# Attention layers on eight Trainium2 cores: one pipeline from the inverse transform to the new image, statistics taken on the row transform, powers on GpSimd

## The chip, the cores and the metric

One Trainium2 chip, eight cores. Each core runs the same program on its own slice: cores 0 to 3 take the first batch entry, 4 to 7 the second, and each owns 8 of the 32 images at the end. There is no exchange between cores. The metric is the device time of the slowest core in microseconds, the median over runs of the whole program.

## The reference

The program is four layers with residual additions, `x = x + layer(groupnorm(x))`, on x of shape 2 x 32 x 128 x 128. Layers 2 and 3 (an upsampled convolution and a spectral product) are outside the change. Layers 0 and 1 are attention layers of one form; the part that matters here begins after the attention output `p` is known in the Fourier domain:

```python
a  = inorm(p + xa)                       # xa: the normalised input image
an = inorm(a)
m  = fno_layer(an, m0, inner_norm, act=gelu)   # inorm(spectral_conv(an)) + skip * an (+ bias), then gelu
m  = fno_layer(m,  m1, inner_norm)             # inorm(spectral_conv(m)) + skip * m
x  = x + (inorm(m) + a)
```

`inorm` takes mean and variance over the 128 x 128 pixels of each image. `spectral_conv` is a 2D real Fourier transform, a product with 64 x 33 complex weights on the low modes, and the transform back. In layer 0 the norms have gains and biases.

## The kernel before

Everything is fp32. An image lies in SBUF as 128 rows (partitions) by 128 columns; the 32 images of a batch entry are worked in units of four (512 columns), so `NU` is 8 units, and the two filters after each other make `NM` = 16 passes. Engines run lists written out by hand, in order; every dependence is a semaphore wait at a place in such a list.

**Inverse transform** (PE lines 1011 to 1035). For each unit, matmuls L1018 (along y) to bank 4, a copy by ACT (L764), matmuls L1027 (along x) to bank 5, and DVE adds the skip image (L1325) and takes per-row statistics of the result (`bn_stats`, L395). After unit 3 and unit 7 a round for 16 images follows: `pe_mean` (L322) averages the rows' means over partitions by a matmul with a constant matrix, `dve_var_in` (L339 to L342) makes the rows' share of the variance, `pe_var` (L328) sums it, ACT takes the square root (`act_std`, L333, with its table load), DVE the reciprocal and the factors (`affine`, L358 to L363). `attention_factors` and `next_factors` do this for the norm of `a` and, from its variance alone, for that of `an`; the second needs a second root (L772). `an` then is scaled out by DVE (L400) into `FF`.

**The steps** (`for i in range(STEPS)` in each engine's list, 26 steps). Pass `i` of a unit: PE transforms along y (L1049), ACT copies the result and a negated half (L782, L783), PE transforms along x with two matmuls per image (L1062, L1063), DVE multiplies by the weights (L1413, L1414, 264 columns), POOL adds both products (L663), PE transforms back (L1074, copied by ACT L795; L1083, copied by ACT L810), DVE takes the statistics of the filtered image (L395). Each of these is one step behind the one before. For every second pass a round for 8 images follows (`round_of`: "first" for the filtered image, "second" for the final norm), in the order mean, variance, root on ACT, factors on DVE. DVE then scales the filtered image (L400, four instructions), adds the skip term (L1395), and in the first filter ACT applies gelu (L789). Gelu and root need different tables of ACT, so each change of function is an `ACT_TABLE_LOAD`. In the second filter DVE takes statistics again, and when the final factors are there ACT scales four images (L803) and POOL adds them to x (L670). DVE adds the attention output to x in steps 3 to 6 (`plus_attention`, L1356). The next group norm (`group_norm`, L373) waits for all of x.

The backpressure waits: PE's `gb` waits for DVE's use of the bank two passes back, `zc` for ACT's copy two passes back, `h` for the copy of the pass before. Banks are 0/4, 1/5, 2/6 in turns, and 3.

## Time and profile before

| | us |
|---|---|
| median of 3 runs | 1098.46 |
| lowest, highest | 1095.97, 1177.16 |
| the profiled execution | 1094.97 |
| its span on the slowest core (7) | 1093.2 |
| spans of the eight cores | 1082.9 to 1093.2 |
| PE matmul busy | 794.8 (73%) |
| DVE busy | 649.9 (59%) |
| POOL busy | 318.7 (29%) |
| ACT busy | 274.7 (25%) |

Read it so: busy time is the sum over an engine's instructions, with overlapping ones counted once; it is an average over stages with different limits. PE's is modelled at its end, since matmuls are pipelined. The granted clock is given as a share of 2.4 GHz; 0.50 is the lower of its two levels. The chain of work is followed back from the last instruction to what released it; its rows name what time was spent on where it mattered.

### The profile page before, as it was taken

The numbers are of one execution on the slowest core, as the hardware profiler recorded it, in microseconds if no ns is written. First come the engines' busy times: TensorE is split into PE (matmuls) and PEld (weight loads), VectorE is DVE, ScalarE is ACT, GpSimd is POOL, SyncE is SP. The second block draws the span as 40 slices with busy tenths as digits, with TensorE's granted clock in tenths as the row PEclk, the third lists the DMA queues.
The fourth block names the chain that finished last, engine by engine and source line by source line (L and its number), as shares of the span: only waits on it lengthen the run. The fifth ranks groups of instructions, "written<-read, shape, count | busy, mean of one in ns | idle before, by whom it ended". The sixth has DMA issues, their size and how long they took to land.

```text
span 1093.2 us, 20214 instructions; the slowest of 8 cores (1082.9 to 1093.2 us)
## 1 busy us (share of the span) xinstructions
PE 794.8 (73%) x8188; PEld 588.4 (54%) x8188; DVE 649.9 (59%) x1732; ACT 274.7 (25%) x597; POOL 318.7 (29%) x438
## 2 busy tenths in 40 slices
PE   0357899989995117789998998307499999379656
PEld 0354666679994116465667998302144434259644
DVE  3868588678778685758968878772011211613332
ACT  0012112223763203101222475311111111063000
POOL 5953268601111692317860111230000000310000
PEclk9988899979995559689998999557789999789878
DMA  7047211110000005421100000029731210035771
GB/s 202 0 94 107 52 31 48 49 43 1 1 1 1 0 0 114 86 52 34 49 20 1 1 2 1 0 65 237 165 86 48 58 38 1 1 79 113 154 142 28
DMA packets 84522, 60.30 MB, mean 55 GB/s; under 512 B 49032, under 2 KB 69676, under 8 KB 84300
## 3 DMA queue, kind: packets, MB, share of 16 engines
q1 hardware_dynamic: 84429, 59.01, 24.5%
q8 instruction: 65, 1.06, 0.4%
q14 instruction: 28, 0.23, 0.1%
HBM read 47.17 MB, written 8.86 MB: 51 GB/s over the span
## 4 chain that ended last, share of the span: by engine, by line
PE 60%; DVE 25%; issue 5%; SPq 3%; ACT 3%; DMA 3%; POOL 1%; DVEq 0%; ACTq 0%
PE bank L1095 5%; PE bank L1004 5%; DVE columns L400 4%; PE bank L1113 4%; PE bank L971 4%; PE bank L1190 3%; PE bank L1049 3%; PE bank L1172 3%; DVE low_columns L395 3%; PE bank L949 3%; PE bank L1063 3%; PE bank L983 3%; PE bank L1062 3%; DVE low_columns L373 2%; DVE columns L1271 2%
## 5 line engine op out<-in xcount | busy, mean ns | idle before, releaser
L654 POOL TENSOR_TENSOR columns<-columns 128x128 f32<-128x128 f32 (+1 forms) x272 | 121.3, 448 | 74.2 <-DVE columns L1321 72.2
L1321 DVE TENSOR_TENSOR columns<-bank,columns 128x384 f32<-128x384 f32 (+1 forms) x272 | 126.5, 539 | 15.9 <-PE bank L971 15.8
L322 PE MATMUL bank<-low_columns 128*128 128x8 f32 (+2 forms) x136 | 27.2, 316 | 121.7 <-DVE low_columns L395 70.0
L1436 DVE SCALAR_TENSOR_TENSOR columns<-bank,columns 128x512 f32<-128x512 f32 x40 | 26.1, 689 | 143.1 <-ACT columns L821 143.1
L1095 PE MATMUL bank<-x_rows,up_mats 120*128 120x512 f32 x160 | 79.9, 644 | 32.5 <-DMA x_rows<-scratch_x 32.5
L322 PEld LDWEIGHTS bank<-low_columns 128*128 128x128 f32 x136 | 25.1, 261 | 125.2 <-DVE low_columns L395 73.2
L400 DVE TENSOR_SCALAR columns<-columns,low_columns 128x128 f32<-128x128 f32 x256 | 90.4, 429 | 0.8
L663 POOL TENSOR_TENSOR columns<-columns 128x264 f32<-128x264 f32 x32 | 24.5, 767 | 197.6 <-DVE columns L1414 183.1
L1095 PEld LDWEIGHTS bank<-x_rows,up_mats 120*128 120x128 f32 x160 | 30.7, 202 | 76.1 <-issue 62.0
L691 POOL MEMSET columns<- 128x12544 f32 x1 | 10.6, 10552 | 204.9 <-DVE low_columns L1441 204.9
L395 DVE BATCH_NORM_STATS2 low_columns<-columns 128x6 f32<-128x128 f32 x320 | 67.6, 279 | 1.2
L971 PE MATMUL bank<-columns,low_columns 96*128 96x384 bf16 (+1 forms) x272 | 63.4, 331 | 6.2 <-DVE columns L1321 2.0
L1004 PE MATMUL bank<-columns 128*32 128x128 f32 (+1 forms) x1632 | 58.0, 276 | 0.9 <-POOL columns L654 0.9
L1271 DVE TENSOR_TENSOR columns<-columns,bank 128x1024 f32<-128x1024 f32 x44 | 50.4, 1213 | 8.6 <-PE bank L929 8.6
L821 ACT ACTIVATE columns<-bank 128x512 f32<-128x512 f32 x40 | 22.1, 599 | 114.5 <-PE bank L1100 114.5
L1113 PE MATMUL bank<-columns 128*32 128x512 f32 x448 | 49.9, 594 | 0.0
L557 POOL TENSOR_TENSOR columns<-columns 128x576 f32<-128x576 f32 (+3 forms) x44 | 46.9, 1066 | 10.3 <-DMA columns<-in_vf 7.1
L1063 PE MATMUL bank<-low_columns,columns 128*128 128x66 f32 x256 | 49.7, 276 | 0.0
L1062 PE MATMUL bank<-low_columns,columns 128*128 128x66 f32 x256 | 49.4, 275 | 0.0
L1004 PEld LDWEIGHTS bank<-columns 128*32 128x32 f32 x1632 | 40.0, 110 | 13.4 <-ACT columns L755 9.2
L1049 PE MATMUL bank<-low_columns,columns 128*128 128x128 f32 x256 | 38.8, 302 | 7.1 <-ACT columns L789 3.9
L328 PE MATMUL bank<-low_columns 128*128 128x8 f32 (+2 forms) x136 | 28.6, 326 | 20.9 <-DVE low_columns L342 20.9
(184 smaller groups left out, 1642.3 us busy)
## 6 DMA issues: line engine op xcount, KB each, us to landing
x_rows<-scratch_x SPq DMA_DIRECT2D x24, 418.8 KB
columns<-in_w3r SPq DMA_DIRECT2D x12, 520.0 KB, 11.6
columns<-in_w3i SPq DMA_DIRECT2D x12, 520.0 KB, 13.5
columns<-scratch_xb SPq DMA_DIRECT2D x32, 192.0 KB
scratch_xn<-columns SPq DMA_DIRECT2D x2, 2048.0 KB, 10.2
columns<-scratch_xn SPq DMA_DIRECT2D x8, 512.0 KB, 10.3
low_columns<-in_w3r SPq DMA_DIRECT2D x4, 520.0 KB, 12.0
low_columns<-in_w3i SPq DMA_DIRECT2D x4, 520.0 KB, 13.6
```

The lines of the kernel that those rows point to most:

```text
L395: last = nc.vector.bn_stats(sb[:, st + 6 * j:st + 6 * j + 6], sb[:, src + n * 128:src + n * 128 + 128])
L400: last = nc.vector.tensor_scalar(sb[:, dst + n * 128:dst + n * 128 + 128], sb[:, src + n * 128:src + n * 128 + 128], sb[:, s_at + n - n0:s ...
L654: nc.gpsimd.tensor_tensor(form(1), form(0), form(1), add).then_inc(S["comb_ready"], 1)
L971: mm(bank[REP[r]][:, 0:3 * KY * nk], sb[0:96, SEL:SEL + 512].bitcast(bf16)[:, 128 * c:128 * c + 128], moving, start=True, stop=True).then_ ...
L1004: last = mm(bank[3 + 3 * (kk % 2)][32 * r:32 * r + 32, n * part:n * part + n], sb[:, at_ + 32 * c:at_ + 32 * c + 32], at(BX + 384 * (k % N ...
L1049: last = mm(bank[(0, 4)[k % 2]][:, 128 * j:128 * j + 128], sb[:, o:o + 128], cst(C_FA, 128), start=True, stop=True)
L1062: mm(dst, sb[:, o:o + 128], cst(C_FB1, 66), start=True, stop=False)
L1063: last = mm(dst, sb[:, o + 64:o + 192], cst(C_FB2, 66), start=False, stop=True)
L1095: mm(bank[k % 4][:, :], up_mats[0:3 * RX, 128 * shifts:128 * shifts + 128], at_part(x_rows, BLK * (k % (2 * NB)) + 3 * shifts, [[NP_, 4], ...
L1113: last = mm(bank[4][32 * block_:32 * block_ + RY, :], back(1 if block_ == 0 else 0, dq), at(o, [[NP_, 4], [1, W]]), start=dq == 0, stop=dq ...
L1271: last = v.tensor_tensor(at(ZZ + 3072 * (k % 2) + 1024 * f, [[32, 32], [1, 32]]), at(X2 + NI * (j + KJ * f), [[0, 32], [1, 32]]), pat(j // ...
L1321: v.tensor_tensor(sb[:, o:o + n], bank[(0, 1, 2, 7)[c % 4]][:, 0:n], sb[:, x:x + n], mult).then_inc(S["bx_ready"], 1)
```

## The change

The inverse transform, the two filters and the new x become one loop of 27 steps. `AHEAD` = 3: the filters' passes start three steps after the inverse transform's, so `ga` of unit 0 stands in the step of the inverse's unit 3.

- The first filter's input is the unscaled sum `p + xa`. Scaling and offset of the norms are worked into the factors behind the filter (`S2` and `C2` of `next_factors`, `MS2`, `SQ2`), and the skip term is added from the unscaled image with a factor for each image (four `scalar_tensor_tensor` in the place of one).
- The second transform gives 64 rows for each image, two images stacked on 128 partitions; so the multiplications and the sum have 132 columns for a unit. GpSimd adds them and writes a negated part beside. The transform back uses 64-row halves of the array with a cosine and a sine matrix, to banks 2 and 6.
- `first_stats` takes `bn_stats` of the row transform (66 partitions, `ZM`, four buffers) instead of the filtered image; mean and variance follow from it with weights by column frequency (12 small matmuls to bank 4). The factors are then known before the last transform `h`, which stands three steps after `zc`; ACT scales while it copies out of PSUM (four instructions in the place of a copy).
- Roots on ACT and reciprocals on DVE go. DVE writes variance plus eps, GpSimd raises it to the power -0.5 (`power`), and DVE waits for it one step later.
- `plus_attention` stands at the end of DVE's steps 9 to 16, one unit each. The last additions to x are made for two units at a time.
- The table of constants grows by 260 columns.

```diff
+        AHEAD = 3
+        STEPS = NM + AHEAD + 8
...
+                for i in range(STEPS):
+                    for kind, k in powers(i):
+                        if kind in ("again", "first"):
+                            power(L, kind, k)
...
+                        tt(at(z + 33, [[99, 2], [1, 66]]), at(T1 + t, [[66, 2], [1, 66]]), at(T2 + t, [[66, 2], [1, 66]]), add)
+                        nc.gpsimd.tensor_scalar(at(z, [[99, 2], [1, 33]]), at(z + 66, [[99, 2], [1, 33]]), -1.0, None, mult).then_inc(S["sp_ready"], 1)
...
+                    r = sb[:, at_:at_ + n]
+                    if kind == "again" or kind == "first" and k < NU // 2:
+                        ts(r, r, EPS, None, add)
+                    nc.gpsimd.tensor_tensor(r, r, at(ROOT, [[0, n]]), ALU.pow).then_inc(S["rstd_ready"], 1)
...
+                    if 0 <= i - AHEAD - 5 < NM:
...
+                        act.wait_ge(S["h_psum"], k + 1)
+                        act.wait_ge(S["first_factors"], (L * NM + m) // 2 + 1)
+                        for n in range(4):
+                            last = nc.scalar.activation(sb[:, o + 128 * n:o + 128 * n + 128], bank[(3, 5)[m % 2]][:, 128 * n:128 * n + 128], ACT.Identity,
+                                                        bias=sb[:, C3 + f + n:C3 + f + n + 1], scale=sb[:, S3 + f + n:S3 + f + n + 1])
+                        last.then_inc(S["h_ready"], 1)
...
+                        nc.scalar.activation(sb[:, GR + 512 * (k % 3):GR + 512 * (k % 3) + 512], bank[0][:, :], ACT.Copy).then_inc(S["ga_ready"], 1)
+                    if 0 <= i - AHEAD - 6 < NU:
+                        u = i - AHEAD - 6
+                        act.wait_ge(S["pre_gelu"], L * NU + u + 1)
+                        nc.scalar.activation(sb[:, FF + 512 * u:FF + 512 * u + 512], sb[:, HH + 512 * u:HH + 512 * u + 512], ACT.Gelu).then_inc(S["gelu_ready"], 1)
...
+                        for h in range(2):
+                            last = nc.scalar.activation(at(ZM + 512 * (k % 4) + 128 * h, [[256, 2], [1, 128]], 0, 66),
+                                                        pat((2, 6)[h], 0, [[128, 2], [1, 128]], 0, 66), ACT.Copy)
+                        last.then_inc(S["zc_ready"], 1)
...
+                    g = first_round(i)
+                    if g is not None:
+
+                        pe.wait_ge(S["first_in"], L * NM // 2 + g + 1)
...
+                        for odd in range(2):
+                            mm(bank[4][:, MEAN:MEAN + 8], column(C_MEAN), at(st + 1 + 3 * odd, [[6, 8]], 0, 66), start=odd == 0, stop=odd == 1)
+                        for odd in range(2):
+                            mm(bank[4][:, VAR:VAR + 8], column(C_POWER), at(VS + 80 + odd, [[2, 8]], 0, 66), start=odd == 0, stop=False)
+                        for odd in range(2):
+                            last = mm(bank[4][:, VAR:VAR + 8], column(C_SPREAD), at(st + 2 + 3 * odd, [[6, 8]], 0, 66), start=False, stop=odd == 1)
+                        last.then_inc(S["first_psum"], 1)
...
+                        for pair in range(2):
+                            for ri in range(2):
+                                for half in range(2):
+                                    o = GR + 512 * (k % 3) + 128 * (2 * pair + half) + 64 * ri
+                                    c = 66 * pair
+                                    last = mm(bank[1][64 * half:64 * half + 64, c:c + 66], sb[:, o:o + 64], cst((C_FB1, C_FB2)[ri], 66),
+                                              start=ri == 0, stop=ri == 1, skip_group_check=True)
+                        last.then_inc(S["gb_psum"], 1)
...
+                        for pair in range(2):
+                            for ri in range(2):
+                                for half in range(2):
+                                    o, c = SP + 198 * (k % 2) + 99 * pair + 33 * (1 - ri), 128 * pair
+                                    last = mm(bank[(2, 6)[half]][0:66, c:c + 128], sb[64 * half:64 * half + 64, o:o + 66], cst((C_COS, C_SIN)[ri], 128, 64 * half, 64 * half + 64),
+                                              start=ri == 0, stop=ri == 1, skip_group_check=True)
+                        last.then_inc(S["zc_psum"], 1)
...
+                def first_stats(m):
+
+                    k = L * NM + m
+                    dve.wait_ge(S["zc_ready"], k + 1)
+                    st = ST + 192 + 48 * (m // 2 % 2)
+                    for j in range(4):
+                        last = v.bn_stats(at(st + 24 * (m % 2) + 6 * j, [[1, 6]], 0, 66), at(ZM + 512 * (k % 4) + 128 * j, [[1, 128]], 0, 66))
+                    if m % 2 == 0:
+                        return
...
+                for i in range(STEPS):
+                    hf, again, further = (attention_round(i - d) for d in range(3))
...
+                    if first_round(i - 1) is not None:
+                        first_factors(first_round(i - 1))
+                    if second_round(i - 1) is not None:
+                        second_factors(second_round(i - 1))
...
+                            for n in range(4 * m, 4 * m + 4):
+                                last = v.scalar_tensor_tensor(col(HH + 128 * n, 128), col(XA + 128 * n, 128), col(MS2 + n, 1), col(HH + 128 * n, 128), mult, add)
+                            last.then_inc(S["pre_gelu"], 1)
...
+                    if 0 <= i - AHEAD - 2 < NM:
+                        first_stats(i - AHEAD - 2)
...
+                    if AHEAD + 6 <= i < AHEAD + 6 + NU:
+                        plus_attention(i - AHEAD - 6)
```

The order within a step is, on PE: `h` (unit i-8), inverse, first statistics, means of the other rounds, `ga` (i-3), `gb` (i-4), variances, `zc` (i-5). On ACT: scaling of `h` (i-8), inverse copy, copy of `ga`, gelu (i-9), copy of `zc` (i-5), scaling for x. On DVE: factors, skip addition (i-9), inverse sum and statistics (i-1), variance inputs, products (i-4), `first_stats` (i-5), variance outputs, `plus_attention` (i-9). On POOL: powers, sum of products (i-4), powers, additions to x.

## Rows read from the trace of the kernel before

**Rows 1.** The chain of work over both stages: start us, us, what.

```profile
215.85 1.10 PE bank L1018 x8
...
242.04 3.55 PE bank L1049 x16
...
368.96 3.20 DVE low_columns L373 x16
...
568.59 1.10 PE bank L1018 x8
...
716.49 6.29 DVE low_columns L373 x32
```

**Rows 2.** Busy time by stretch: us, engines' busy us, PEclk, DMA share, GB/s.

```profile
215.00:369.00 154.00, 120.08 (x884) 115.31 (x884) 115.44 (x445) 73.21 (x142) 22.43 (x25) 0.79 0.04 13
283.00:304.00 21.00, 20.04 (x180) 19.65 (x178) 16.24 (x62) 16.12 (x27) 3.00 (x4) 1.00 0.01 2
```

**Rows 3.** The chain of work within the steps of the first layer.

```profile
284.82 1.16 PE bank L1049 x8
...
290.73 0.27 PE bank L1062 x2
...
292.56 0.41 PE bank L328 x4
...
295.26 1.16 PE bank L1049 x8
...
344.85 1.04 PE bank L322 x4
```

**Rows 4.** Timeline of PE in the second layer's x2 transform: start, us, instructions.

```profile
426.51 4.56 PE L889 MATMUL bank<-low_columns,columns 128*64 128x52 f32 x140 [1.17 <-issue]
```

**Rows 5.** ACT: a row of the timeline, then groups by form with mean ns.

```profile
335.99 1.64 ACT L803 ACTIVATE columns<-columns,low_columns 128x128 f32<-128x128 f32 x4
...
L782 ACT ACTIVATE columns<-bank 128x512 f32<-128x512 f32 x32 | 19.1, 596 | 12.9 <-PE bank L1049 12.9
L783 ACT ACTIVATE columns<-bank 128x256 f32<-128x256 f32 x32 | 12.1, 377 | 0.0
L789 ACT ACTIVATE columns<-columns 128x512 f32<-128x512 f32 x16 | 10.1, 630 | 1.8 <-DVE columns L1395 1.5
```

**Rows 6.** DVE: rows of the timeline, then groups by form with mean ns.

```profile
263.20 2.68 DVE L1356 SCALAR_TENSOR_TENSOR low_columns<-columns,low_columns 128x128 f32<-128x128 f32 x8
283.41 0.86 DVE L395 BATCH_NORM_STATS2 low_columns<-columns 128x6 f32<-128x128 f32 x4
...
L1395 DVE SCALAR_TENSOR_TENSOR columns<-columns,low_columns 128x512 f32<-128x512 f32 x32 | 24.0, 751 | 1.1
L1325 DVE TENSOR_TENSOR columns<-bank,columns 128x512 f32<-128x512 f32 x16 | 11.1, 691 | 19.8 <-PE bank L1027 19.8
L1413 DVE TENSOR_TENSOR columns<-bank,low_columns 128x264 f32<-128x264 f32 x32 | 13.7, 427 | 9.1 <-PE bank L1063 9.1
L342 DVE SCALAR_TENSOR_TENSOR low_columns<-low_columns 128x16 f32<-128x16 f32 x24 | 4.2, 177 | 0.8
```

**Rows 7.** POOL: groups by form with mean ns.

```profile
L654 POOL TENSOR_TENSOR columns<-columns 128x128 f32<-128x128 f32 x256 | 116.7, 456 | 72.1 <-DVE columns L1321 70.2
L686 POOL TENSOR_SCALAR columns<-columns,low_columns 128x224 f32<-128x224 f32 x2 | 4.0, 2008 | 9.5 <-DMA columns<-in_perm 9.5
L560 POOL TENSOR_SCALAR columns<-columns,low_columns 128x64 f32<-128x64 f32 x2 | 0.6, 318 | 0.2
```

**Rows 8.** Busy time by single microseconds, columns as in rows 2.

```profile
1039.00:1040.00 1.00, 0.39 (x7) 0.11 (x1) 0.00 (x0) 0.00 (x0) 0.00 (x0) 1.00 1.06 198
...
1044.00:1045.00 1.00, 0.64 (x21) 0.64 (x24) 0.00 (x0) 0.00 (x0) 0.00 (x0) 0.50 1.04 192
...
1048.00:1049.00 1.00, 0.83 (x22) 0.55 (x13) 0.28 (x2) 0.00 (x0) 0.00 (x0) 1.00 1.05 198
```

More of the change, by code:

```diff
@@ L39 @@
 C_EDGE = C_MASK + 2
-NCONST = C_EDGE + 2
+C_COS, C_SIN = C_EDGE + 2, C_EDGE + 130
+C_POWER, C_SPREAD, C_MEAN, C_HALF = (C_EDGE + 258 + i for i in range(4))
+NCONST = C_EDGE + 262
 TAPS = 12
@@ L195, in build @@
         BI = WI + 2 * 66
-        assert BI + 32 <= NLOW
+        ROOT = BI + 32
+        assert ROOT + 1 <= NLOW
         XA = NLOW
@@ L227, in build @@
         GR = XT
-        SP, T1, T2, ZM = (GR + 3 * 768 + 528 * i for i in range(4))
-        assert ZM + 1024 <= XC
+        SP = GR + 3 * 512
+        T1, T2 = SP + 2 * 198, SP + 2 * 198 + 2 * 132
+        ZM = T2 + 2 * 132
+        assert ZM + 4 * 512 <= XC
         LN = GG
@@ L412, in build, with step_of, attention_round, first_round @@
         NM = 2 * NU
-        STEPS = NM + 10
-        def round_of(i):
-            u, w = i - 4, i - 7
-            if u % 2 == 1 and 0 < u < NM:
-                return "first", u // 2, 8 * (u // 2 % 4)
-            if w % 2 == 1 and NU < w < NM:
-                return "second", w // 2, 32 + 8 * (w // 2 % 4)
-            return None
-        def round_stats(kind, group):
-            return ST + 48 * (group % 2) + (192 if kind == "second" else 0)
+        AHEAD = 3
+        STEPS = NM + AHEAD + 8
+        def step_of(i, first, period, n):
+            k, r = divmod(i - first, period)
+            return k if r == 0 and 0 <= k < n else None
+        def attention_round(i):
+            return step_of(i, 5, 4, 2)
+        def first_round(i):
+            return step_of(i, AHEAD + 4, 2, NM // 2)
+        def second_round(i):
+            return step_of(i, AHEAD + 16, 2, NU // 2)
+        def powers(i):
+            kinds = (("again", attention_round(i - 1)), ("first", first_round(i)), ("attention", attention_round(i)), ("second", second_round(i)))
+            return [(kind, k) for kind, k in kinds if k is not None]
+        POWERS = [one for i in range(STEPS) for one in powers(i)]
+        MADE = [one for one in POWERS if one[0] in ("again", "first")]
+        def power_of(L, kind, k):
+            return len(POWERS) * L + POWERS.index((kind, k)) + 1
+        def power_at(kind, k):
+            if kind == "attention":
+                return RS + 16 * k, 16
+            if kind == "again":
+                return DV + 32 + 16 * k, 16
+            return (RS + 32 if kind == "first" else RS + 48) + 8 * (k % 2), 8
         def modes_at(u, j, half):
@@ new lines, in _ @@
+                    if second_round(i - 1) is not None:
+                        q = second_round(i - 1)
+                        act.wait_ge(S["out_factors"], NU // 2 * L + q + 1)
+                        for k in (2 * q, 2 * q + 1):
+                            f = 8 * (q % 2) + 4 * (k % 2)
+                            for n in range(4):
+                                o = HH + 512 * k + 128 * n
+                                last = nc.scalar.activation(sb[:, o:o + 128], sb[:, o:o + 128], ACT.Identity,
+                                                            bias=sb[:, C5 + f + n:C5 + f + n + 1], scale=sb[:, S5 + f + n:S5 + f + n + 1])
+                            last.then_inc(S["out_ready"], 1)
@@ L813, in copy_up @@
+                rounds["std"] += 2 + NU // 2
             def copy_up(g):
@@ L1008, in _ @@
                 pe.wait_ge(S["sy_ready"], NKP * (L + 1))
-                for u in range(NU + 1):
-                    if u < NU:
-                        k = L * NU + u
-                        if u >= 1:
+                for i in range(STEPS):
+                    if 0 <= i - AHEAD - 5 < NM:
+                        m = i - AHEAD - 5
+                        k = L * NM + m
+                        pe.wait_ge(S["zc_ready"], k + 1)
+                        if m >= 2:
+                            pe.wait_ge(S["h_ready"], k - 1)
+                        elif m == 1:
+                            pe.wait_ge(S["p_used"], NU * (L + 1))
+                        for j in range(4):
+                            o = ZM + 512 * (k % 4) + 128 * j
+                            last = mm(bank[(3, 5)[m % 2]][:, 128 * j:128 * j + 128], sb[0:66, o:o + 128], cst(C_D, 128, 0, 66), start=True, stop=True)
+                        last.then_inc(S["h_psum"], 1)
+                    if i < NU:
+                        k = L * NU + i
+                        if i >= 1:
```

370 lines of the change are left out of this document (181 added, 189 removed).

## The prediction

> **What bounds the kernel now.** I read the page first for its chain: matrix work carries more than half of it, vector work a quarter, so a change that only moves one engine's load has to be followed through the order of the queues. The part that the diff touches is run twice, once a layer. Its ends are in the chain of work: from the first matmul of the inverse transform (L1018) at 215.85 to the statistics of the next group norm (L373) at 368.96, and from 568.59 to 716.49 [rows 1]. That is 153.1 and 147.9 us, 301.0 of the profiled run's 1094.97; outside it nothing changes but the constants' load. PE and DVE are each busy for about 115 of 154 us there [rows 2], so neither alone is the bound. The stage falls in three parts. Until 242.04 the inverse transform runs and then waits for the factors of the first half, 26.2 us. Then come the steps: two of them repeat every 10.44 us (284.82 to 295.26 [rows 3]), and PE is busy for 20.0 of 21 us at the full clock [rows 2], so here PE is the bound. After the last filter matmuls of the full-clock part the units drain one after the other through DVE's rounds: from the mean matmul at 344.85 alone it is 24 us [rows 3].
>
> **How the changed steps run.** Each step of the new loop (27 a layer) is one pass of every engine over its list, and engines wait for each other inside it. What each piece costs:
>
> PE, for one unit of four images at full clock: the first transform 0.9 us (eight instructions, half of the 16 in 1.8 that a filter's second one takes from 290.73 to 292.56 [rows 3]). The second transform keeps its 16 instructions, but with 64 output rows each in two halves of the array: 140 such, with 52 columns, took 4.56 us [rows 4], 33 ns each, so 16 with 66 columns 0.6 us, a saving of 1.2. The third becomes 16 instructions on 64 rows of input. No row has that form. If the halves don't overlap, each costs the 0.11 us of today's 16 in 1.83, in all 1.8; if they overlap as column halves do, 0.9. I take 0.9: it is nearest to the rows of halves. The last transform stays at 0.9. The new statistics take 12 small matmuls per two units, three times the group of four in 0.41 us at full clock and 1.02 at half [rows 3]: 1.2 or 3.1 us.
> The Trainium skill (TensorEngine Tiling, Key Properties and Restrictions) says that different tiles can run in parallel and row tiles must write different banks, as here; by it the third transform costs 0.9 and the sum is unchanged, without it each step has 0.9 more on PE. The same section says that changing the tiling mode drains TensorE, which happens three times a unit now and speaks against the change; no run here shows its price.
>
> ACT, for one unit: the copy of the first transform 0.6, its negated half (0.38) goes; two copies of 256 columns, 0.38 each, overlapping to 0.67; the copy of the filtered image (0.6) becomes four scalings, four of which take 1.64 [rows 5]; gelu 0.63. Table loads for the root go, one for gelu stays in a layer.
>
> DVE: four scalings of the image go (1.1 us a unit), the scaled input of the first half goes (1.1), both multiplications shrink from 264 to 132 columns (0.43 to about 0.3 each). Their place is taken by four additions of 0.33 in the first half (8 took 2.68), by one of 0.75 in the second; statistics of a unit stay at 0.86 for four, the sum of the inverse at 0.69, a small linked operation at about 0.21 (0.18 and the hop) [rows 6].
>
> POOL: an addition of 132 columns, 0.46, a negation of 66, about 0.3 as for 64 columns, and powers of 8 or 16 columns. No row has a power. Below stand the 0.32 of a 64-column operation, above the dearest one of moderate size, 2.0 us for 224 columns [rows 7]. I take 0.35, nearest in size.
>
> **Adding it up, first layer.**
> Steps 0 to 4: first image after 5.2 us as today, then 2.0 for step 2, plus 0.9 in step 3 and 0.6 more in step 4: 13.6.
> Steps 5 to 8: DVE and its waits. Sum and statistics 1.6, multiplications 0.6, transform statistics 0.9 to 1.5, and 4 to 6 small operations: 5.3 a step; 7.8 in step 5, where variance, second matmul and copy follow each other, 5.8 in step 6: 24.1.
> Steps 9 to 16 decide. ACT's list is scaling, first copy, gelu, third copy, and DVE ends each step with the statistics of that third copy and then adds the attention output (1.3, now one unit in each step). So in even steps a chain forms: DVE factors 0.65, ACT 1.64 + 0.5 + 0.54 + 0.67 less overlaps and with two hops 3.5, DVE statistics and sums 1.5, plus_attention 1.3: 7.0 us, where DVE itself has 5.4. In odd steps PE's small matmuls wait for those sums at the end of the step before, and first, second and third transform are queued behind them: 1.2 + 0.9 + 0.6 + 0.9 to the third copy, 0.8, statistics 0.9, attention 1.3, less the 1.3 of the step before that they overlap: 5.3 at full clock. PE has then sat idle for 3 to 4 us. After such a pause the clock was granted at 0.50 when work came back (idle from 1039.4, 0.50 at 1044, full again in 1048 [rows 8]). With the first 3.5 us at half clock the odd step is 7.4; all at half clock it is 9.6. I take 7.0. Steps 9 and 10 carry the second half's attention rounds, 7.9 and 8.2. Sum: 7.9 + 8.2 + 6 x 7.0 = 58.1.
> Steps 17 to 21: no attention addition, no gelu; 5.5, 5.1, 7.4 (first final round), 4.8, 4.8: 27.6.
> From step 22: two additions and statistics, the last round (mean, 1.0; variance in, 0.9; variance, 1.0 at half clock; power 0.6 with hops; factors 0.9), eight scalings 3.2, one addition on POOL 1.3: 19.5. Today the mean matmul at 344.85 [rows 3], with two more rounds behind it, lies 24 us ahead of the end; this is the largest saving.
> Together 142.9 against 153.1. The second layer starts with the clock up, 1.4 less: 141.5 against 147.9. The stages give 16.6. Off go 0.8 a layer for gelu's table load inside step 9, and 0.5 for 133 KB more constants, which land before the first matmul but push the weights: 14.5 left. 1094.97 - 14.5 = 1080.5. The median of the runs shown is 3.5 over the profiled run, so 1084.
>
> **Where the load goes.** Nothing is free on DVE's cover: the powers of the first rounds lie behind at least 2.5 us of DVE work before anyone waits; the powers of the two attention rounds and of three of the four final rounds lie on the path.
>
> **Rivals.**
> A. The forecast, 1084: the waits inside a step eat most of the removed work. For it speaks the queue order worked out above.
> B. The engines overlap better: odd steps at full clock (5.3), steps 17 to 21 at 22, the start at 37 and even steps a little under 7. Then a layer takes about 131, 39 us less in all: 1060. For it: PE's load of 3.3 to 4 us a step leaves slack, and DVE's own load is only 95 to 100 us a layer. Lower still, down to 1035, if ACT's copies don't meet DVE as I lay them. Against: the pauses of PE.
> C. The other side, one mechanism: the clock stays at half from step 5 to 21, because each two steps have a pause. Four odd steps at 9.6 instead of 7.0 give 10 us, the steps before and after 10 more, 163 a layer: 24 us over today, 1122. With some sixteen such steps in both layers it breaks even at an odd step of 7.9 and is slower by 2% from 9.3. For it: half clock in the drain today (four small matmuls take 1.02), with PE waiting on DVE. Against: the pauses at 1039 to 1053 brought half clock for about 4 us at a time only.
> D. Powers at 2.0 us: 1.7 more at about five and a half places a layer, 9 a layer, 18 in all: 1102, no gain. At 3.6 us each it would be slower by 2%.
>
> **How the numbers follow.** A 0.45, B 0.30, C 0.10, D 0.15. About 2% (22 us) is what a measurement of this kernel can tell from no change, so faster means under 1076.5: all of B and a fifth of A, 0.39. Slower, over 1120.4: most of C and the dear end of D, 0.12. Within 2%: 0.49. The range takes in B and D and most between: 1045 to 1112; A's own is 1070 to 1096.
>
> **What would show it.** Right: in the chain of the stage, steady pairs of 13 to 15 us with ACT's scalings and copies, and PE's 66-row statistics, taking turns with DVE; no table loads for roots; the last mean matmul about 10 us before the next group norm. Granted clock 0.7 to 0.9 in the steady part. Third transform: 16 instructions in 0.9 us shows the row halves overlap, 1.8 that they don't. Wrong: a stage under 133 us (the chains overlap, B), a clock of 0.50 through the steady part (C), or POOL's power over 1 us with DVE's factors waiting for it (D).

## The result, and the profile after

The changed kernel takes 1127.2 us (median of 4 runs) beside 1098.3 us for the kernel before; the ratio is 1.025, 95% interval 1.021 to 1.029. It is slower by 2.5%, where 1084 us was forecast, in a range of 1045 to 1112: the time lies above the range, and the change loses where a gain was forecast. Some executions run in a slower state, with the cores of one die at a lower clock; the ratios leave these out, the medians do not.

The page of the changed kernel (profiled execution, slowest core 6, span 1124.9 us), its engine rows, its chain by engine and the group of the powers:

```profile
PE 817.9 (73%) x8508; PEld 598.2 (53%) x8508; DVE 594.4 (53%) x1585; ACT 260.2 (23%) x639; POOL 386.8 (34%) x514
...
PE 55%; DVE 25%; ACT 5%; issue 5%; SPq 4%; POOL 3%; DMA 3%; DVEq 0%; ACTq 0%
...
L706 POOL TENSOR_TENSOR low_columns<-low_columns 128x8 f32<-128x8 f32 (+1 forms) x32 | 63.2, 1976 | 57.9 <-DVE low_columns L1446 39.5
```

DVE lost 55 us of work and ACT 14, as the change says; POOL gained 68, and 63.2 of it are the 32 powers. PE has 23 us more busy time at a lower clock. The chain of work on the same core, start us, us, what; it answers to [rows 1, 3]:

```profile
218.99 1.74 PE bank L1089 x8
...
241.32 2.94 POOL low_columns L706
...
270.63 2.97 POOL low_columns L706
...
280.07 1.02 PE bank L1112 x4
...
282.80 1.91 PE bank L1135 x8
284.70 1.08 PE bank L1147 x16
285.78 1.93 PE bank L1163 x16
...
291.32 0.66 ACT columns L828 x2
...
298.36 1.91 PE bank L1135 x8
...
310.31 0.61 PE bank L1112 x4
...
345.88 1.68 POOL low_columns L706
...
357.67 3.26 POOL low_columns L706 x2
...
367.86 1.66 POOL low_columns L706
...
372.07 1.03 PE bank L333 x4
...
375.16 1.66 POOL low_columns L706
...
382.34 0.68 DVE low_columns L389 x3
...
580.09 1.10 PE bank L1089 x8
...
750.12 2.99 DVE low_columns L389 x15
```

The stage runs from the first matmul of the inverse transform to the next group norm: 163.3 and 170.0 us here, where the page of before had 153.1 and 147.9 [rows 1]. On the eight cores of each profiled execution the mean is 150.9 and 150.6 before, 163.8 and 166.3 after, while the rest of the span is 786.6 and 787.8: the whole loss, 28.6 us, is in these two stages. Two things in the chain matter. Seven powers stand in it in each layer, on every core, 14.2 us a layer: those of the two attention rounds (241.32, 270.63), that of the last first round (the first of the two at 357.67) and those of the four final rounds. The powers of the attention rounds' followers are not in it. And a pair of steps is 15.6 us at 282.80 (13.7 and 13.9 for the next two), where two steps took 10.44 before [rows 3]; in it the first and the third transform run at their half-clock length (1.91, 1.93; 0.99 and 1.03 at full clock, as a run below shows).

The powers by form (mean ns of one), who waited for them, and the granted clock of four stretches (columns as in [rows 2]):

```profile
L706 POOL TENSOR_TENSOR low_columns<-low_columns 128x8 f32<-128x8 f32 x24 | 39.7, 1658 | 47.1 <-DVE low_columns L1446 39.5 <-DVE low_columns L362 6.9
...
L706 POOL TENSOR_TENSOR low_columns<-low_columns 128x16 f32<-128x16 f32 x8 | 23.4, 2930 | 10.8 <-DVE low_columns L362 10.5
```

```profile
  DVE low_columns L374: 21.1, 12
```

```profile
282.00:296.00 14.00, 10.78 (x102) 9.56 (x102) 7.72 (x34) 6.18 (x16) 3.61 (x6) 0.74 0.01 2
303.00:317.00 14.00, 10.78 (x114) 9.72 (x113) 8.19 (x37) 6.25 (x17) 3.37 (x5) 0.88 0.01 2
317.00:331.00 14.00, 10.65 (x103) 9.43 (x102) 8.30 (x36) 5.14 (x14) 3.36 (x5) 0.79 0.01 1
345.00:359.00 14.00, 10.05 (x52) 9.12 (x51) 9.12 (x35) 6.61 (x18) 5.52 (x4) 0.50 0.00 1
```

A power of 8 columns costs 1.66 us and one of 16 costs 2.93, so 0.16 us for each further column if the two sizes lie on one line; DVE's factors (L374) stood idle 21.1 us for 12 of them. The clock is 0.74 to 0.88 in these stretches of the steady steps and 0.50 in the last 37 us of the stage.

### The profile page after: what moved, and what is told of

Read it like the earlier page. It is cut to its first block, busy times and chain, and to the rows that moved or that the text cites. A ratio compares the mean times of both kernels' runs of the same rounds, so it can differ in the third digit from the quotient of the medians.

```text
span 1124.9 us, 20873 instructions; the slowest of 8 cores (1111.2 to 1124.9 us)
## 1 busy us (share of the span) xinstructions
PE 817.9 (73%) x8508; PEld 598.2 (53%) x8508; DVE 594.4 (53%) x1585; ACT 260.2 (23%) x639; POOL 386.8 (34%) x514
## 4 chain that ended last, share of the span: by engine, by line
PE 55%; DVE 25%; ACT 5%; issue 5%; SPq 4%; POOL 3%; DMA 3%; DVEq 0%; ACTq 0%
PE bank L1176 5%; PE bank L1062 4%; PE bank L1029 4%; PE bank L1194 4%; DVE columns L416 3%; PE bank L1253 3%; PE bank L1135 3%; PE bank L1163 3%; PE bank L1007 3%; POOL low_columns L706 3%; PE bank L1271 2%; PE bank L1041 2%; DVE low_columns L389 2%; DVE columns L1353 2%; DVE low_columns L1428 2%
## 5 line engine op out<-in xcount | busy, mean ns | idle before, releaser
L596 POOL TENSOR_TENSOR columns<-columns 128x132 f32<-128x132 f32 (+4 forms) x76 | 60.6, 797 | 109.8 <-DVE columns L1537 98.4
L333 PE MATMUL bank<-low_columns 128*128 128x8 f32 (+2 forms) x72 | 16.7, 354 | 99.2 <-DVE low_columns L389 53.8
L706 POOL TENSOR_TENSOR low_columns<-low_columns 128x8 f32<-128x8 f32 (+1 forms) x32 | 63.2, 1976 | 57.9 <-DVE low_columns L1446 39.5
L333 PEld LDWEIGHTS bank<-low_columns 128*128 128x128 f32 x72 | 15.3, 296 | 100.6 <-DVE low_columns L411 46.4
L828 ACT ACTIVATE columns<-bank,low_columns 128x128 f32<-128x128 f32 x128 | 48.1, 462 | 53.4 <-DVE low_columns L1460 25.2
L1428 DVE BATCH_NORM_STATS2 low_columns<-columns 66x6 f32<-66x128 f32 x128 | 27.8, 277 | 51.9 <-ACT columns L854 51.9
L1135 PE MATMUL bank<-low_columns,columns 128*128 128x128 f32 x256 | 49.0, 353 | 0.0
L1081 PE MATMUL bank<-low_columns,columns 66*128 66x128 f32 x256 | 47.9, 347 | 0.0
L1163 PE MATMUL bank<-low_columns,columns 64*66 64x128 f32 x512 | 46.8, 336 | 0.0
L1081 PEld LDWEIGHTS bank<-low_columns,columns 66*128 66x128 f32 x256 | 41.3, 246 | 6.5 <-issue 6.5
## 6 DMA issues: line engine op xcount, KB each, us to landing
columns<-in_w3i SPq DMA_DIRECT2D x12, 520.0 KB, 13.9
```

Source lines behind the costliest of these rows:

```text
L596: link(nc.gpsimd.tensor_tensor(o, a, b_, op), gp, "pool")
L706: nc.gpsimd.tensor_tensor(r, r, at(ROOT, [[0, n]]), ALU.pow).then_inc(S["rstd_ready"], 1)
L1081: last = mm(bank[(3, 5)[m % 2]][:, 128 * j:128 * j + 128], sb[0:66, o:o + 128], cst(C_D, 128, 0, 66), start=True, stop=True)
L1135: last = mm(bank[0][:, 128 * j:128 * j + 128], sb[:, o:o + 128], cst(C_FA, 128), start=True, stop=True)
L1163: last = mm(bank[(2, 6)[half]][0:66, c:c + 128], sb[64 * half:64 * half + 64, o:o + 66], cst((C_COS, C_SIN)[ri], 128, 64 * half, 64 * half ...
```

## The experiments

The first runs take two suspects, the dear power and the clock, out one at a time and together; the others test the order on ACT, the merger of the loops, and one part of the change by itself. "Filler" below is matmuls whose result nobody reads, put in to keep PE busy.

All ratios are to the kernel before on the same chip, with 95% intervals; 0.01 is 11 us. "Stages" is the mean over the eight cores of the profiled execution, first and second layer, in us.

| run | what | median us | ratio | stages |
|---|---|---|---|---|
| (changed kernel) | | 1127.2 | 1.025 (1.021 to 1.029) | 163.8, 166.3 |
| cheap_root | roots left out | 1096.3 | 0.999 (0.997 to 1.002) | 150.8, 147.8 |
| scalar_root | six roots a layer on ACT | 1099.0 | 1.002 (1.000 to 1.005) | 150.7, 149.9 |
| filler | 8 matmuls more in steps 11 to 18 | 1107.7 | 1.010 (1.007 to 1.013) | 158.1, 158.5 |
| filler_half | 4 of them | 1115.4 | 1.017 (1.013 to 1.022) | 159.2, 159.1 |
| copy_first | ACT's order | 1113.9 | 1.014 (1.009 to 1.020) | 158.9, 157.2 |
| ahead9 | merger undone | 1157.6 | 1.056 (1.051 to 1.061) | 179.9, 177.8 |
| together | scalar_root + filler + copy_first | 1092.7 | 0.996 (0.994 to 0.999) | 150.2, 147.5 |
| together_late | and filler in steps 20 to 25 | 1095.2 | 1.000 (0.998 to 1.002) | 149.8, 147.9 |
| cheap_filler | cheap_root + filler | 1083.2 | 0.988 (0.985 to 0.991) | 142.6, 141.4 |
| cheap_both | and copy_first | 1078.9 | 0.984 (0.981 to 0.988) | 143.4, 140.5 |
| scalar_filler | scalar_root + filler | 1091.1 | 0.994 (0.991 to 0.997) | 145.8, 145.1 |
| scalar_filler_half | with 4 | 1091.8 | 0.996 (0.994 to 0.998) | 148.2, 146.8 |
| packed | before + packed transforms | 1078.9 | 0.983 (0.980 to 0.986) | 141.7, 140.8 |
| packed_pool | and four roots a layer on POOL | 1101.9 | 1.001 (0.997 to 1.005) | 151.8, 150.6 |
| packed_gelu | packed, gelu first on ACT | 1093.1 | 0.997 (0.994 to 0.999) | 146.5, 146.3 |
| packed_order | and gelu's table early | 1088.0 | 0.995 (0.992 to 0.997) | 145.8, 145.6 |
| packed_drain | and filler in steps 18 to 25 | 1085.3 | 0.990 (0.988 to 0.993) | 145.8, 145.3 |
| packed_fill | packed + that filler alone | 1078.1 | 0.983 (0.981 to 0.985) | 141.1, 142.0 |

**The price of the power.** First rival D, the dear power, against rival C, the clock. Each power becomes a cheap operation on the same columns.

```diff
-nc.gpsimd.tensor_tensor(r, r, at(ROOT, [[0, n]]), ALU.pow).then_inc(S["rstd_ready"], 1)
+nc.gpsimd.tensor_scalar(r, r, 0.0, 1.0, mult, add).then_inc(S["rstd_ready"], 1)
```

> The changed kernel with GpSimd's power replaced by a multiply with 0 and an add of 1 in one instruction on the same columns, so all 32 roots are left out and nothing else moves. Dear power (rival D): in the chain of the changed kernel powers stand for about 14 us a layer (2.94, 2.97, 1.68, 3.26, 1.66 and 1.66); at about 0.35 us each some 12 us a layer go, so 1127 becomes about 1100 to 1104, and the rest of the loss is elsewhere. Clock or step order alone (rival C, or A mis-sized): the powers overlap other work and the time stays above 1120.

Measured: 28 us less by the ratios (0.999 for 1.025), 31.5 in the stages. The replaced operation took 0.20 us on POOL, and the group of waits for it reads, in the same form as above:

```profile
  DVE low_columns L374: 1.9, 6
```

This is somewhat more than the 12 us a layer expected, so D holds in mechanism and is larger: it alone is the size of the loss against before. Leaving the roots out changes data, not the work of any other engine. The seven powers of a layer's chain, less the seven cheap operations in their place, are 12.8 us, 25.6 in both layers; the other 6 us came with them, by the clock or by the order in the lists, and are not separated.

Then the roots themselves stay, and six of the sixteen powers a layer go back to ACT and DVE:

```diff
+act.wait_ge(S["var_ready"], rounds["std"] + 3 + q)
+nc.scalar.activation(sb[:, RS + o:RS + o + 8], bank[7][:, VAR + o:VAR + o + 8], ACT.Sqrt, bias=sb[:, EPSC:EPSC + 1]).then_inc(S["std_ready"], 1)
...
-dve_var_out(dve, 8, 48 + 8 * (q % 2))
...
-dve.wait_ge(S["rstd_ready"], power_of(L, "second", q))
+dve.wait_ge(S["std_ready"], (4 + NU // 2) * L + 5 + q)
+L_(v.reciprocal(col(RS + 48 + 8 * (q % 2), 8), col(RS + 48 + 8 * (q % 2), 8)))
```

> The changed kernel with the roots of the first attention half and of the four final rounds taken back to ScalarE (square root) and VectorE (reciprocal), as the kernel before has them; the first rounds and the second attention half stay on GpSimd. Dear power: about 2.4 us go at the first attention round and again at its follower, and about 1.3 us at each of four final rounds, some 8 to 9 us a layer, so 1108 to 1112. If table loads (1.28 us each in the changed kernel) and hops take the place of the power: 1120 to 1127.

The same is done for the first attention half. Measured: 25 us less, where 15 to 19 were expected; which part of the sum was too small is not shown, but the followers' powers, which the expectation counted, stand in no chain. By the ratios nearly the whole effect of the powers goes with these twelve instructions; the distance to cheap_root, 3 us, is within the intervals. That does not put all the others beside other work: the power of the second attention half is still paid, and steps 9 and 10 take 20.6 and 20.5 us here where cheap_root has 18.5 and 18.0. Steps 11 to 16 make up for a part of it (41.9 and 42.1 against 43.4 and 42.5).

**The clock.** Filler at the end of PE's list in steps 11 to 18:

```diff
+for j in range(8):
+    mm(bank[7][:, 256:384], cst(C_FA, 128), cst(C_FA, 128), start=True, stop=True, skip_group_check=True)
```

> The changed kernel with eight 128-column matmuls of constants into unused columns of bank 7 added at the end of PE's list in steps 11 to 18 (1.8 us a step at full clock); their result is not used. If the pauses of PE and the clock they bring are the loss (rival C): the granted clock between 282 and 338 us rises from 0.63 to 0.88 towards 1, pairs of steps go from 13.8 to about 12.5 us, and the time falls by about 8 to 10 us, to 1117 to 1119. If ACT and DVE set the pair: same pair, 1125 to 1131. If PE's own queue sets it: each step is 1.8 us longer, 1150.

Measured: 16 us less by the ratios, though PE was given 32 us of work more. Granted clock, and the chain, in the steady part of this run (core 6):

```profile
303.00:317.00 14.00, 14.00 (x159) 13.28 (x159) 9.49 (x42) 6.67 (x18) 3.71 (x6) 1.00 0.01 2
317.00:331.00 14.00, 14.00 (x163) 13.16 (x163) 10.20 (x42) 6.81 (x18) 3.34 (x5) 1.00 0.01 2
```

```profile
300.03 0.99 PE bank L1135 x8
301.02 0.62 PE bank L1147 x16
301.64 1.03 PE bank L1163 x16
302.67 1.98 PE bank L1168 x16
...
312.20 0.99 PE bank L1135 x8
```

The clock is 1.00 instead of 0.79 to 0.88, the first and third transform take 0.99 and 1.03 instead of 1.91 and 1.93, and a pair takes 12.17 us with nothing but PE in it, 3.96 of it filler (L1168, twice 1.98). More work on PE can make the kernel faster only through the clock, so PE's pauses cost the changed kernel some 16 us by it (the intervals leave 11 to 21), net of the filler's own time. That is rival C's mechanism, in part of the steps. The Trainium skill (TensorE: Matmul & The Clock Gate, What's actually happening) says that TensorE's clock is gated according to how busy the engine has been; by that rule, filler work speeds the kernel, and this trace agrees (0.79 to 0.88 without, 1.00 with it).

> The changed kernel with four filler matmuls a step instead of eight in steps 11 to 18. With eight PE was never idle there: a pair took 12.2 us, 4.0 of it filler. If four keep the clock up too, the pair falls towards the chain's 11.5 and the time lies below 1107, about 1101 to 1104. If the clock falls again between them: pairs of 13 to 14 us, 1112 to 1125.

With four the clock from 303 to 331 us is 0.88 on core 6, so it does fall between them, and 9 of the 16 us are left. A smaller filler is not the better one here.

**Is it one cause or two?**

> The changed kernel with all roots left out (as in the run with the cheap operation, 1096) and the filler matmuls in steps 11 to 18. If clock and power are two causes that add up: 1096 less 13 to 19 is 1077 to 1083. If the pauses came from waiting for powers, so that the filler finds little left to gain: 1090 to 1096.

> The same with ScalarE's third copy ahead as well: no price of a root, full clock in steps 11 to 18, and the shorter list. If the step's chain is still ScalarE's list after that: 5 to 10 us less than with roots out and filler alone, about 1075. If VectorE's and PE's part of the chain sets the pair: the same within 3 us.

Roots left out and filler give 0.988, 12.6 us under the roots alone: the two causes add up. Moving the copy as well gives 4 us more by the medians, with intervals that overlap, and nothing in the stages (284.0 and 283.9 us in all): with the filler PE is busy all through a pair of 12.2 us, so these two runs can't tell what ACT's order is worth without it. With ACT roots in place of none:

> The changed kernel with the roots of the first attention half and of the final rounds on ScalarE (1099 alone) and eight filler matmuls, the copies in their old order. If power and clock add up: 1099 less 13 is 1084 to 1088, and the moved copy is what held the three edits together at 1092.7 (with a root on ScalarE behind it). If they overlap: 1091 to 1095.

> The same with four filler matmuls. If four hold the clock: 2 to 5 us below the kernel with eight. If not: 3 to 10 us above it, towards 1099.

By the ratios scalar_filler is 9 us under scalar_root, about 1090, and 1084 to 1088 was expected if the two add up in full; the intervals leave room for either. The steps say more. In the three kernels with eight filler matmuls so far, steps 11 to 16 take 38.2 to 38.8 us a layer, whatever they took before: 42.7 and 44.2 in the changed kernel, 43.4 and 42.5 in cheap_root, 41.9 and 42.1 in scalar_root. So the filler gives least where there was least to take. The stages stay 7.0 us over cheap_filler's, and 5.5 of these are in steps 9 and 10 (21.0 and 20.6 us against 18.2 and 17.9), where the power of the second attention half is still paid. Four fillers do as well as eight by the ratios, within the intervals, though the stages are 4 us longer.

**The order on ACT.** ACT's list in a step, with one move:

```diff
 scaling of h
 zi copy
+third transform's copy (L854)
 first transform's copy (L843)
 gelu (L847)
-third transform's copy (L854)
```

> The changed kernel with one move on ScalarE: the copy of the third transform stands ahead of the copy of the first transform and of gelu in each step. If ScalarE's list is a link of the pair's chain, as the chain of waits shows it (scaling, first copy 0.60, gelu 0.5, third copy, then the transform's statistics on VectorE), an even step loses about 1.1 us with gelu and 0.6 without, some 6 us a layer: 1127 becomes 1113 to 1117. If another way round the step is as long (PE's small matmuls behind the statistics): 1 to 3 us in all, 1123 to 1127.

12 us less, as expected from the chain: the steps 9 to 16 fall from 64.1 to 60.4 us in the first layer and from 65.7 to 59.0 in the second, all other parts by a little. So the chain through ACT's list that the forecast laid out is real. It does not add up with the others:

> The changed kernel with the three edits in one: roots of the first attention half and of the final rounds on ScalarE, the filler matmuls in steps 11 to 18, and the third copy ahead on ScalarE. Alone the roots gave 28 us and the filler 19.5. If dear power and clock are two causes that add up: 1127 less 47 is 1080, with the copy's few us 1070 to 1080. If they overlap (the same waits shortened twice): 1085 to 1095.

> The changed kernel with roots of the first half and the final rounds on ScalarE, the third copy ahead, filler in steps 11 to 18 as before, and six more filler matmuls in steps 20 to 25. Without these it took 1092.7, with steps 17 to 24 at 39 us and the tail at 10.6, at half clock. If the clock is still a cause there: 2 to 4 us a layer, 1085 to 1089. If ScalarE and VectorE set the last steps: 1091 to 1096.

Expected were 1070 to 1080, from medians of different chips; the ratios of the three alone (25, 16 and 12 us) come to 1074. With all three the ratio is 0.996, no lower than scalar_filler without the moved copy. In steps 11 to 16 the filler's PE is the bound again (38.3 and 37.5 us), which leaves the moved copy little to give. The first layer's part before step 9 is 42.3 us here and 38.2 there. A likely reason, not tested alone: in ACT's list the root of the first half now stands behind the third copy, whose matmuls PE runs only after the variance. Filler in the last steps brings nothing, though it does raise the clock (core 2, 345 to 359 us: 0.74 for 0.50); expected were 2 to 4 us a layer. Its chain on core 2 says why this does not settle what the half clock costs there:

```profile
355.69 4.17 PE bank L1183 x24
```

That is the filler itself, between two small matmuls that others wait for. Steps 17 to 21 are about 1.6 us shorter than in together and the rest of the stage 2.7 us longer.

**Is the merger the loss?** With AHEAD = 9 the filter waits until the inverse transform is done.

> The changed kernel with the first filter transform nine steps behind the inverse transform instead of three, so the two no longer overlap. If the merged pipeline gains (the forecast: steps 3 to 8 do the work of both): six more steps of 1.5 to 2 us, but steps 5 to 10 are cheaper, 5 to 12 us more a layer, 1137 to 1150. If the merger is what costs: not above 1127.

34 us more by the ratios, above the 10 to 23 expected. DVE's first addition (L1504) comes 65.3 and 63.8 us into the stage instead of 43.4 and 42.7; the next eight steps take 58 us instead of 64 to 66, and the rest is the same. The merger of inverse transform and filter is a gain, by the stages some 14 us a layer; it isn't what costs.

**One part alone on the kernel before.** packed takes only the 64-row halves of the second and third transform, with the smaller spectrum product and without ACT's negated copy, into before's loop. As both halves' banks now belong to one pass, the third transform also waits for the copy of the pass before. In short form:

```diff
-for j in range(4): two matmuls of 128 columns of GR into bank[1 or 5][:, 66 * j ...]
+for pair, ri, half: mm(bank[1 or 5][64 * half:64 * half + 64, c:c + 66], sb[:, o:o + 64], ...)
-for j in range(4): mm(bank[2 or 6][0:66, 128 * j ...], sb[:, o:o + 66], cst(C_E, 128))
+for pair, ri, half: mm(bank[(2, 6)[half]][0:66, c:c + 128], sb[64 * half:64 * half + 64, o:o + 66], ...)
```

> The kernel before with one part of the change alone: the second transform writes two 64-row halves, the spectrum is multiplied as 132 columns, the third transform reads 64-row halves into banks 2 and 6, and the negated copy goes; steps, roots and statistics stay as before. PE is the bound of the steady pairs (10.44 us, 20.0 of 21 us busy) and each unit needs about 1.0 us less: some 12 full-clock units a layer give 10 to 12 us, so 1098 becomes 1074 to 1080. If VectorE (about 9.5 us a pair) takes over as the bound at once: 1085 to 1092. If changing the tile shape costs PE what the halves save: 1098 or more.

18 us less than before, ratio 0.983, as expected: this beats both kernels. In its chain (core 2) two steps take 9.00 us, not 10.44:

```profile
287.10 0.91 PE bank L1054 x8
...
288.03 0.60 ACT columns L785
...
288.64 1.28 ACT L337
...
289.94 0.27 ACT low_columns L337
...
290.22 0.69 ACT L791
...
291.52 0.64 ACT columns L791
...
292.20 1.16 PE bank L1054 x8
293.36 0.62 PE bank L1069 x16
293.98 1.03 PE bank L1083 x16
295.01 1.09 PE bank L1093 x8
296.09 0.91 PE bank L1054 x8
```

In each pair the chain stays 4.2 us on ACT (288.0 to 292.2): copy, table load, root, table load, gelu. That invited three attempts on those loads.

> The kernel before with the packed transforms, and the roots of those four first rounds between which gelu runs moved to GpSimd's power (8 columns, about 1.66 us), so that ScalarE keeps gelu's table. In the packed kernel's chain a steady pair is 9.0 us and holds a table load of 1.28 and what follows it; PE's own load is 7.3. If the loads are the bound there and the power lies beside other work: 1 to 1.7 us for each of four pairs a layer, 8 to 13 us, so 1079 becomes 1066 to 1071. If VectorE waits for the power instead (rival D in another place): 1079 to 1090.

> The kernel before with the packed transforms, and gelu put first in ScalarE's list of a step, the root behind it. In the packed kernel's chain PE's next first transform waits for copy 0.60, table load 1.28, root, second load, gelu 0.64, in each pair of 9.0 us. If that chain is the bound: 1.5 us a pair over four to five pairs, 12 to 15 us in all, 1079 becomes 1064 to 1067. If gelu in front waits for VectorE's scaling and so delays the copy: no change or worse, 1079 to 1085.

> The same, and one column of gelu at the end of each step with a root, so that gelu's table is loaded behind the copies and not ahead of the next gelu (the extra column is not used). If the load ahead of the next gelu is still in the chain: 1.3 us for each of four pairs a layer, up to 10 us less than the kernel without it. If it is not: the same time within 2 us.

In packed_gelu gelu stands ahead of the root in ACT's list; packed_order adds one column of gelu at the end of the step. All three missed: 20, 15 and 12 us more than packed by the ratios (19.9, 10.3 and 8.9 in the stages). With the root on POOL, DVE waits for each power (core 2; start us, us, instruction, idle before it):

```profile
277.88 0.23 DVE L363 TENSOR_SCALAR low_columns<-low_columns 128x8 f32<-128x8 f32 x1 [1.83 <-POOL low_columns L679]
```

The eight powers of both layers cost 20 us, though each takes 1.66. The power stands behind the sum of the products in POOL's list (275.83 to 276.22 on this chain), and whether an earlier place would save it was not tried. After it DVE's scaling, gelu and PE's next transform follow in the chain, and from 280 to 295 us the granted clock is 0.66, where packed has 1.00. With gelu moved ahead of the root the load stands ahead of the root instead, and DVE waits for that (core 2):

```profile
278.00 1.28 ACT L337
...
279.29 0.28 ACT low_columns L337
...
280.63 1.12 DVE columns L404 x4
...
281.78 0.76 DVE columns L1405
...
287.95 1.28 ACT L337
```

The pair is 9.95 us there. As these chains read, a load or a power that DVE waits for at the start of its step costs more than the load did in its old place.

> The same as the last, and six 128-column matmuls of constants into unused bank 0 at the end of PE's list in steps 18 to 25 (their result is not used). In the packed kernel the drain after about 315 us runs at half clock: four matmuls of the mean take 1.04 us, of the variance 1.03, the third and last transform 1.9 and 2.0. If the clock follows PE's pauses, as the filler in the changed kernel suggests, those halve: some 3 to 5 us a layer, 6 to 10 us less. If the filler is in the way of the mean matmuls: 0 to 5 us more.

> The kernel before with the packed transforms (1079) and six 128-column matmuls of constants into unused bank 0 at the end of PE's list in steps 18 to 25. If the half clock of the drain costs what the slower pieces there suggest: 3 to 6 us less, 1073 to 1076. If the filler stands in the way as much as it gives back: 1078 to 1082.

Filler in the drain gave nothing on packed (0.983 both), with the clock raised from 0.50 to 0.66 between 325 and 340 us on core 2. On packed_order the ratio is 5 us lower, with intervals that meet, and the stages are the same (291.4 and 291.1 us). This filler doesn't pay, but that is not to say that the half clock is cheap: on core 2 of packed_fill two groups of filler (2.25 and 2.76 us) stand in the first layer's chain, so the faster matmuls gave back about as much as the filler took.

## Why the prediction was wrong

The parts of the stage, mean of eight cores, first and second layer:

| part | forecast, first layer | changed | cheap_root | cheap_filler |
|---|---|---|---|---|
| to step 9 | 37.7 | 43.4, 42.7 | 38.5, 38.2 | 38.6, 37.4 |
| steps 9 and 10 | 16.1 | 21.4, 21.4 | 18.5, 18.0 | 18.2, 17.9 |
| steps 11 to 16 | 42.0 | 42.7, 44.2 | 43.4, 42.5 | 38.3, 38.2 |
| steps 17 to 21 | 27.6 | 35.8, 37.3 | 32.5, 31.2 | 29.6, 30.0 |
| from step 22 | 19.5 | 20.6, 20.6 | 17.9, 17.9 | 17.9, 17.9 |
| stage | 142.9 | 163.8, 166.3 | 150.8, 147.8 | 142.6, 141.4 |

The parts are cut at DVE's additions of the skip term (L1504, and L1507 from step 17). With 141.5 for the second layer, and the 0.8 a layer for gelu's table load that the forecast counts outside the table, the stages were forecast at 286.0 us. They took 330.1, which is 44.1 more.

**The failed step is the price of the power.** "I take 0.35, nearest in size" chose between 0.32 and 2.0 by the number of columns, from other operations [rows 7]; measured are 1.66 for 8 columns and 2.93 for 16. The second is beyond the upper bound too, which came from an operation of 224 columns: the kind of operation set the price more than the width. The places were nearly right: the forecast put five on the path (two attention rounds, three of the four final rounds), and the chain holds seven, with the fourth final round and the last first round. Rival D had the mechanism and the place; at 2.0 us a power it gave 9 us a layer. Leaving the roots out gave 13.0 and 18.5, which is 31.5 of the 44.1 us.

**The second is steps 17 to 21.** With the roots out the stages are still 12.6 us over the forecast, and 8.5 of these are in steps 17 to 21, forecast at 27.6 with no half clock in them: the mean granted clock there was 0.62 and 0.65 in cheap_root. Filler up to step 18 brings step 17 from 8.1 and 7.7 us to 5.4, where the forecast has 5.5; steps 19 to 21 stay longer, 18.8 and 19.2 us for 17.0 in cheap_filler, and why is open. The start and steps 9 to 16 make the rest, and from step 22 the forecast was too high. The terms that it lists from step 22 on come to some 12 us and not to 19.5; in the chain most of the third final round lies there as well as the last (its power at 367.86).

**The clock in the steady steps was no miss of the forecast.** It held 7.0 us for an odd step where 5.3 is the full-clock length, and steps 11 to 16 took 42.7 and 44.2 for 42.0. What the filler takes off there, 4 to 5 us a layer, is the price that the forecast had already put in. So it is chance that cheap_filler's stages, 142.6 and 141.4, are the forecast's own numbers: they are 3.7 us too short in steps 11 to 16 and too long in steps 9 and 10 and 17 to 21. Rival C's mechanism is real, but its stage of 163 and its 1122 us are near the measured 163.8, 166.3 and 1127 by chance too. It had half clock from step 5 to 21; the mean of steps 11 to 16 was 0.81 and 0.75, and most of the loss is powers.

**What was right.** The steady pair was forecast at 14.0 us and is 15.6, 13.7 and 13.9. The third transform's 16 instructions on row halves take 1.05 us at full clock and 1.93 at half, against 0.9 taken and 1.8 feared, so the halves overlap; the second takes 0.62, as forecast (0.6). No table load for a root is left, one for gelu is. The chain alternates between ACT's scalings and DVE as laid out, and copy_first confirms the place of ACT's list in it. The last mean matmul (372.07) stands 10.3 us ahead of the next group norm, for "about 10". The merger gains.

**What was not seen.** Small operations of DVE wait for POOL's additions (below), 2.6 us at three places of the chain from 350 to 366 us.

Of the signs named for each rival, "POOL's power over 1 us with DVE's factors waiting for it" is the one that came.

## What to carry to other kernels

Where an operation has no row, its kind can say more about its price than its size: here even the dear bound of 2.0 us was too low for 16 columns. Measure it alone before it is put on a chain with nothing beside it. A wait at the head of an engine's step can cost more than its length, as in packed_pool, where eight powers of 1.66 us, 13 in all, took 20 us, with the clock at 0.66 for 1.00. A loss of that kind shows as slow matmuls, so look at the granted clock before counting PE's work. When filler is put in, look whether it stands in the chain itself: then it tells what filler is worth, not what the clock is. A total that agrees with a forecast proves little until its parts do. And try each part of a change alone: here the packing was worth 1.7%, and the rest of the change took back more than that.

## What the runs showed of the hardware

An operation of DVE with two inputs in SBUF that starts while POOL adds two tensors ends only when the addition ends. In the changed kernel (core 6; start us, us, engine, line):

```profile
350.35 0.47 DVE L1428 BATCH_NORM_STATS2 low_columns<-columns 66x6 f32<-66x128 f32 x2
350.85 0.78 DVE L1433 TENSOR_TENSOR low_columns<-low_columns 66x8 f32<-66x8 f32 x1
351.67 0.23 DVE L1434 SCALAR_TENSOR_TENSOR low_columns<-low_columns 66x16 f32<-66x16 f32 x1
351.94 1.23 DVE L1436 TENSOR_TENSOR low_columns<-low_columns 66x16 f32<-66x16 f32 x1
```

```profile
350.35 1.26 POOL L730 TENSOR_TENSOR low_columns<-low_columns,columns 128x512 f32<-128x512 f32 x1 [2.80 <-ACT columns L865]
351.88 1.26 POOL L730 TENSOR_TENSOR low_columns<-low_columns,columns 128x512 f32<-128x512 f32 x1 [0.28 <-ACT columns L865]
```

L1433 and L1436 take 0.17 us elsewhere (294.93, 295.40 in the same layer); here they end when POOL's addition ends (351.61 and 351.63; 353.14 and 353.17). The statistics of one input at 350.35 are not slowed. The Trainium skill (GPSIMD Engine Reference, Specifications) says that GpSimd shares its SBUF interfaces with VectorE, and that they contend when a VectorE instruction has two SBUF inputs; the trace agrees.

A power on POOL costs by the column: 1.66 us for 8, 2.93 for 16, which on a line through the two is 0.39 us and 0.16 a column, where a multiply and add of 8 columns took 0.20. And added work on PE made the kernel faster: 32 us of matmuls whose result nobody reads took 16 us off.
